# Two small negations moved from VectorE to GpSimd, router weights spread over steps, paired exponentials in the last attention group

### Which function is being tuned?

```python
x = x + 0.5 * ffn(layernorm(x))       # ffn below
x = x + attn(layernorm(x))            # 16 heads of 8, rope, softmax over 2048 keys
x = x + 0.5 * ffn(layernorm(x))

def ffn(h):
    probs = softmax(h @ router_w + router_b)
    topw, topi = top_k(probs, 4);  topw = topw / sum(topw)
    c = sum(one_hot(topi, 16) * topw[..., None], axis=2)       # 2048 x 16
    for e in range(16):
        acc += (gelu(h @ w1[e] + b1[e]) @ w2[e] + b2[e]) * c[:, e, None]
    return acc
```

### What was edited?

Four things are changed. After the reduction to `mx`, GpSimd forms the negated maxima's rounded part and residue in three operations, where VectorE had two; TensorE then waits for GpSimd. In block 0 of both feed-forward phases the weights of blocks 1 to 3 are transposed in steps 1, 4 and 7, and the two copies by ScalarE take one step each; these weights are stored to DRAM by GpSimd's queue. TensorE's first step waits for the comparisons that last read `logit` in PSUM, and no longer for the finished weights. From step 5 of the last attention group an exponential takes two heads (128x1024) from a pair of banks, one pair of them in the free slot of the ring. `BESIDE_SCORES` goes from 3 to 4.

```diff
-            s_at, s_rd, s_o = sem("acc_transposed"), sem("rden"), sem("o")
+            s_at, s_o = sem("acc_transposed"), sem("o")
...
+        s_compared = sem("compared_with_threshold")
+        TRANSPOSE_AT, SPREAD_COPY = (1, 4, 7), (2, 5, 8)
...
                 for dst, src in ((wqk[:], "wqk"), (wv[:], "wv")):
                     sp.dma_start(dst, dram[src]).then_inc(s_ahead, 16)
                 sp.wait_ge(s_ahead, 16 * 2)
-            for b in range(NB):
-                sp.wait_ge(s_cT, b + 1)
-                sp.dma_start(c_scratch[b], cT[:, b * BLK:(b + 1) * BLK]).then_inc(s_c_stored, 16)
-            sp.wait_ge(s_c_stored, 16 * NB)
-            sp.sem_inc(s_c_all[0], 16)
+            sp.wait_ge(s_cT, 1)
+            sp.dma_start(c_scratch[0], cT[:, 0:BLK]).then_inc(s_c_all[0], 16)
+            sp.wait_ge(s_c_all[0], 16)
 
             def load_late():
                 k_scratch, q_scratch = scratch
...
                     load_late()
                 if u % HALVES or by_tensor_engine(b, u):
                     return
+                if u == 0:
+                    sp.wait_ge(s_c_stored, 16 * (NB - 1))
                 sp.wait_ge(s_gc, b * UNITS + u - 6)
                 row = c_scratch[b, e] if isinstance(b, int) else c_scratch[bass.ds(b, 1), e].squeeze(0)
                 sp.dma_start(c_all[:, e % 4, :], row.partition_broadcast(P)).then_inc(s_c_all[e % 4], 16)
...
                 nc.gpsimd.tensor_copy(onehot[0:2 * E, :], onehot_in).then_inc(s_tables, 1)
                 pool.wait_ge(s_small, 16 * 5)
                 nc.gpsimd.tensor_copy(identr[:], ident[:]).then_inc(s_tables, 1)
+            def store_weights():
+                for b in range(1, NB):
+                    pool.wait_ge(s_cT, b + 1)
+                    pool.dma_start(c_scratch[b], cT[:, b * BLK:(b + 1) * BLK]).then_inc(s_c_stored, 16)
+
             if not first:
+                store_weights()
                 for b in range(NB - 1):
                     store(pool, b, s_out)
                 pool.wait_ge(s_out, 16 * (NB - 1))
...
                 pool.wait_ge(s_c2, 1)
                 for c, m in AFTER_ROUTING:
                     split_low(c, m)
+                store_weights()
 
         @block.scalar
         def _(act):
...
                 act.wait_ge(s_down, b * UNITS + u + 1)
                 nc.scalar.copy(gh[:, u % 4, :], gc[:, u % 4, :]).then_inc(s_ghi, 1)
                 if isinstance(b, int) and b == 0:
-                    if u + 1 < NB:
-                        copy_c2T(u + 1)
-                        copy_cT(u + 1)
-                    if u == TURN - 1:
-                        act.wait_ge(s_c_stored, 16 * NB)
+                    if u in SPREAD_COPY:
+                        copy_c2T(SPREAD_COPY.index(u) + 1)
+                    if u - 1 in SPREAD_COPY:
+                        copy_cT(SPREAD_COPY.index(u - 1) + 1)
                 elif u == 1:
+                    act.wait_ge(s_c_stored, 16 * (NB - 1))
                     copy_acc(b - 1)
 
             def copy_acc(b):
...
                 n = ts.stop - ts.start
                 thr = top8[:, ts, TOPK - 1:TOPK].to_broadcast([P, n, E])
                 nc.vector.tensor_tensor(gt[:, ts, :], LOGIT[part][:, ts, :], thr, ALU.is_gt)
-                ch.link(nc.vector.tensor_tensor(eq[:, ts, :], LOGIT[part][:, ts, :], thr, ALU.is_equal))
+                nc.vector.tensor_tensor(eq[:, ts, :], LOGIT[part][:, ts, :], thr, ALU.is_equal).then_inc(s_compared, 1)
+                dve.wait_ge(s_compared, part + 1)
                 nc.vector.tensor_tensor_scan(cs[:, ts, :].rearrange(flat), first_e[:, ts, :].rearrange(flat),
                                              eq[:, ts, :].rearrange(flat), 0.0, ALU.mult, ALU.add)
                 ch.link(nc.vector.tensor_reduce(tot[:, ts], gt[:, ts, :], AX_X, ALU.add))
...
             def step(b, u):
                 last = isinstance(b, int) and b == NB - 1
                 if isinstance(b, int) and (b, u) == (0, 0):
-                    pe.wait_ge(s_c2, len(PARTS))
+                    pe.wait_ge(s_compared, len(PARTS))
                 if not (last and u + LEAD >= UNITS):
                     mids(b, u + LEAD)
                     if (u + LEAD) % HALVES == 0 and by_tensor_engine(b, u + LEAD):
                         spread((u + LEAD) // HALVES)
                 e, half = u // HALVES, u % HALVES
-                if isinstance(b, int) and b == 0 and u + 1 < NB:
-                    transpose_weights(u + 1)
+                if isinstance(b, int) and b == 0 and u in TRANSPOSE_AT:
+                    transpose_weights(TRANSPOSE_AT.index(u) + 1)
                 if u == 0:
                     pe.wait_ge(s_acc, b + 1)
                     for n, b2 in enumerate((b2h, b2l)):
...
                     mm = nc.tensor.matmul(acc[:], wp[:, w], gp[:, u % 4, :], start=False,
                                           stop=(u == UNITS - 1 and n == 2))
                 mm.then_inc(s_down, 1)
-                if u == 3:
-                    if isinstance(b, int) and b == 0:
-                        pe.wait_ge(s_c2T, NB)
-                    else:
-                        transpose_y(b - 1)
+                if u == 3 and not (isinstance(b, int) and b == 0):
+                    transpose_y(b - 1)
 
             def transpose_y(b):
 
...
+    PAIRED_FROM = 5
...
     PROJECT_FROM = {0: 1, 6: 2, 12: 3, 18: 4}
     VALUES_FROM = 4
     BEFORE_MAXIMA = 8
-    BEFORE_SCORES, BESIDE_SCORES = 4, 3
+    BEFORE_SCORES, BESIDE_SCORES = 4, 4
     BEFORE_FEED_FORWARD = 4
 
     with ExitStack() as ctx:
...
-        mx = sb("mx", [P, HG * TPB])
+        mx, mneg = sb("mx", [P, HG * TPB]), sb("mneg", [P, TPB, HG])
...
 
             for G in range(NGR):
                 group(G, G, 0)
+
+        def paired(G, s):
+
+            return isinstance(G, int) and G == NGR - 1 and s >= PAIRED_FROM
+
+        def rows_joinable(G):
+
+            return len(BY_GPSIMD) + 2 * G + 2
+
+        def score_pair(pair):
+
+            return ring[:, LAST_ACC] if pair == 0 else st_ps[:, 0:2]
 
         def exists(G):
 
...
                     pool.wait_ge(s_gstored[n - 1], 48)
                 nc.gpsimd.tensor_tensor(g_lo[:], raw[:, 0, :], f32(g_hi[:]), ALU.subtract).then_inc(s_glo, 1)
 
+            mf = mfull[:].rearrange("p t (h r) -> p t h r", r=QUAD)
+            mq = mx[:].rearrange("p (h t) -> p t h", t=TPB)
+            pool.wait_ge(s_init, 2)
+            for G in range(NGR):
+                pool.wait_ge(s_mm, G + 1)
+                if G:
+                    pool.wait_ge(s_st, rows_unit(G - 1) + 1)
+                nc.gpsimd.tensor_scalar(mf[:, :, :, ROW_M], mq, -1.0, None, ALU.mult)
+                ch.link(nc.gpsimd.tensor_scalar(mneg[:], mq, -1.0, None, ALU.mult))
+                ch.link(nc.gpsimd.tensor_tensor(mf[:, :, :, ROW_M + PLANES], mneg[:],
+                                                f32(mfull[:]).rearrange("p t (h r) -> p t h r", r=QUAD)[:, :, :, ROW_M],
+                                                ALU.subtract))
+
         @block.scalar
         def _(act):
             def copy_rows(G):
...
             def group(G, k, it):
                 for s in range(STEPS):
                     T = G * STEPS + s
+                    if paired(G, s):
+                        for pair in range(PAIRS):
+                            act.wait_ge(s_st, score_unit(G, s, 2 * pair + 1) + 1)
+                            act.wait_ge(s_pv, 2 * (T - DEEP + 1))
+                            nc.scalar.activation(probs[:, 2 * (T % DEEP) + pair, :].rearrange("p (n c) -> p n c", c=BLK),
+                                                 score_pair(pair), ACT.Exp, scale=SCALE).then_inc(s_exp, 2)
+                        continue
                     for head in range(HG):
                         if s == 1 and k and head == 2:
                             copy_acc(G - 1)
...
             def reduce_max(G, k, u, bank):
                 V = G * MU + u
                 if u == 0:
-                    wait(dve, s_mm, G * 3 - 3)
+                    wait(dve, s_mm, G - 1)
                 dve.wait_ge(s_mx, V + 1)
                 pair, t, c = max_unit(u)
                 part = mpart[:, k % 2].rearrange("p (h t) c -> p h t c", t=TPB)
...
 
             def negate_max(G, k):
                 dve.wait_ge(s_red, G * MU + MU)
+                if G:
+                    dve.wait_ge(s_pool, rows_joinable(G - 1))
                 nc.vector.tensor_reduce(mx[:], mpart[:, k % 2], AX_X, ALU.max).then_inc(s_mm, 1)
-                dve.wait_ge(s_mm, G * 3 + 1)
-                if G:
-                    dve.wait_ge(s_st, rows_unit(G - 1) + 1)
-                mf = mfull[:].rearrange("p t (h r) -> p t h r", r=QUAD)
-                mq = mx[:].rearrange("p (h t) -> p t h", t=TPB)
-                if isinstance(G, int) and G == 0:
-                    dve.wait_ge(s_init, 2)
-                nc.vector.tensor_scalar(mf[:, :, :, ROW_M], mq, -1.0, None, ALU.mult).then_inc(s_mm, 1)
```

(18 more changed lines are left out.)

### What did one profiled run look like?

One profiled execution on the slowest core, in us unless ns is written; L12 is line 12 of the kernel. 1 busy time (PEld: TensorE's weight loads), 2 busy tenths in 40 slices (PEclk: granted clock), 3 DMA queues, 4 the chain that ended last, 5 costly groups with the idle time before them and its releaser, 6 DMA issues. The chain is left out here.

```text
span 1114.2 us, 23027 instructions
## 1 busy us (share of the span) xinstructions
PE 1080.0 (97%) x8302; PEld 598.5 (54%) x8302; DVE 1004.5 (90%) x1408; ACT 927.2 (83%) x1664; POOL 49.2 (4%) x37
## 2 busy tenths in 40 slices
PE   8899999999999999999999999999999979999998
PEld 4587777855444344443434443444334447787876
DVE  6699898989999999999999999999995477898987
ACT  5788888842699999999999999999999767888886
POOL 5200000025100000000000000000000000000000
PEclk9999999999999999999999999999999999999999
DMA  8133322467100000000000000000000002233231
GB/s 216 39 92 93 92 87 85 142 210 256 39 12 1 11 11 11 1 11 11 11 1 11 11 11 1 12 11 1 1 2 1 1 2 64 93 103 95 94 99 53
DMA packets 38046, 58.51 MB, mean 53 GB/s; under 512 B 3808, under 2 KB 13152, under 8 KB 37920
## 3 DMA queue, kind: packets, MB, share of 16 engines
q1 hardware_dynamic: 37040, 56.05, 16.5%
q0 software_dynamic: 240, 0.79, 0.2%
q10 hardware_dynamic: 672, 0.42, 0.1%
HBM read 49.64 MB, written 9.70 MB: 53 GB/s over the span
## 5 line engine op out<-in xcount | busy, mean ns | idle before, releaser
L1121 DVE TENSOR_REDUCE at_mpart<-at_ring_ps 128x2 f32<-128x1024 f32 x512 | 582.5, 1217 | 6.6 <-PE at_ring_ps L1275 5.0
L1105 ACT ACTIVATE stage<-at_st_ps 128x512 f32<-128x512 f32 x1024 | 546.4, 597 | 42.0 <-PE at_st_ps L1299 25.6
L1299 PE MATMUL at_st_ps<-qm,kr 32*128 32x512 f32 x1024 | 323.7, 495 | 0.0
L1309 PE MATMUL at_acc_ps<-stage,at_v 128*9 128x256 f32 x4096 | 316.7, 381 | 6.4 <-ACT at_acc_s L1039 6.4
L1299 PEld LDWEIGHTS at_st_ps<-qm,kr 32*128 32x128 f32 x1024 | 159.0, 181 | 209.6 <-ACT stage L1105 145.9
L1275 PE MATMUL at_ring_ps<-kr,qm 32*128 32x512 f32 x1024 | 255.4, 495 | 1.6 <-DVE at_mpart L1121 1.6
L390 ACT ACTIVATE f_g<-f_mid_ps,b 128x512 f32<-128x512 f32 x256 | 177.0, 692 | 57.3 <-PE f_mid_ps L703 57.1
L558 DVE TENSOR_TENSOR f_gc<-f_g,f_c_all 128x512 f32<-128x512 f32 x236 | 163.3, 692 | 30.5 <-ACT f_g L390 15.2
L569 DVE TENSOR_TENSOR f_gl<-f_gc,f_gh 128x512 fp32r<-128x512 f32 x256 | 176.7, 690 | 0.3
L405 ACT CAST f_gh<-f_gc 128x512 fp32r<-128x512 f32 x256 | 156.4, 611 | 1.3 <-DVE f_gc L558 1.3
L1309 PEld LDWEIGHTS at_acc_ps<-stage,at_v 128*9 128x9 f32 x4096 | 61.3, 88 | 132.5 <-issue 70.9
(11 more groups left out here) (195 smaller groups left out, 583.5 us busy)
## 6 DMA issues: line engine op xcount, KB each, us to landing
f_c_all<-c_scratch SPq DMA_DIRECT2D x118, 256.0 KB, 3.1
stage<-in_w SPq DMA_DIRECT2D x8, 512.0 KB, 8.2
kr<-k_scratch SPq DMA_DIRECT2D x16, 256.0 KB, 4.0
qm<-q_scratch SPq DMA_DIRECT2D x16, 256.0 KB, 2.6
stage<-in_rope SPq DMA_DIRECT2D x4, 512.0 KB, 7.9
k_scratch<-stage SPq DMA_DIRECT2D x6, 256.0 KB, 3.0
q_scratch<-at_by_gpsimd_hi SPq DMA_DIRECT2D x6, 256.0 KB, 2.5
x_tok<-in_x SPq DMA_DIRECT2D x4, 256.0 KB, 6.1
```

Source lines behind the costliest of these rows:

```text
L1105: nc.scalar.activation(probs[:, 2 * (T % DEEP) + head // 2, head % 2 * BLK:(head % 2 + 1) * BLK], st_ps[:, n % SCORES, :], ACT.Exp, scale= ...
L1121: nc.vector.tensor_reduce(part[:, 2 * pair:2 * pair + 2, t, c], ring[:, bank], AX_X, ALU.max).then_inc(s_red, 1)
L1299: nc.tensor.matmul(st_ps[:, n % SCORES, :], kr[rows, g, s * P:(s + 1) * P], qm[g][rows, :], start=True, stop=True).then_inc(s_st, 1)
L1309: mm = nc.tensor.matmul(acc[QUAD * h:QUAD * h + VW, at:at + HALF], v[:, s, g * HG + h, :], probs[:, 2 * ((G * STEPS + s) % DEEP) + h // 2, ...
```

### How long did it take before?

| | before |
|---|---|
| time, median of 3 (lowest, highest) | 1115.46 us (1114.84, 1115.65) |
| the profiled execution: its time, its span | 1116.16 us, 1114.2 us |
| PE (TensorE) busy | 1080.0 us, 97% |
| DVE (VectorE) busy | 1004.5 us, 90% |
| ACT (ScalarE) busy | 927.2 us, 83% |
| POOL (GpSimd) busy | 49.2 us, 4% |
| 128x1024 maximum reductions | 512, 582.5 us busy, mean 1217 ns |
| 128x512 exponentials | 1024, 546.4 us busy, mean 597 ns |

### What happened to the run time?

The kernel needs nearly the same time, 0.35% less.

The changed kernel takes 1111.28 us (median of 7 runs, 1110.81 to 1111.91) against 1114.84 us (median of 7) before: a ratio of 0.9965, 95% interval 0.9955 to 0.9975. It is faster by 3.6 us, where 10.96 us (1115.46 to 1104.5) were forecast. The profiled executions have spans of 1109.5 and 1114.2 us, 4.7 us apart.

The account below looks back on a forecast made before the run. VectorE was taken to bound attention, TensorE to carry the feed-forward gains to the end. 5 (attention) + 2 (last group) + 6 (feed-forward phases) = 13 us, 2 us kept back: 1104.5 us predicted, between 1100 and 1110.5.

Parts of the forecast that it names:

- VectorE was the bound of attention, so that 0.36 us less of it in each of 15 groups would bring 5 us: Attention: VectorE, busy 99.41 of 100 us, loses two negations, about 0.36 us a group, 5.4 us over 15 groups; taken as 5.
- GpSimd's three operations take 0.8 to 0.9 us and come in time: Group maxima: three dependent GpSimd operations take 0.8 to 0.9 us against VectorE's 0.4; nearly 0.7 us slack makes lateness cheap.
- The last group gains 2 us, because two pairs of banks end ScalarE's waits: Last attention group: ScalarE idles 0.66 us a step; two pairs of banks give back some 0.2 us in 11 steps, 2 us.
- The second feed-forward phase gains 4 us, two by the earlier start and two by the spread copies: Second feed-forward phase: first step about 2 us earlier, no longer awaiting finished weights; one ScalarE copy a step saves 2 us.
- The first feed-forward phase gains 2 us: First feed-forward phase: one copy a step keeps ScalarE near TensorE's 1.4 us a step in steps 0 to 3, saving 2 us.
- kept back 2 us: Whole kernel: 2 us held back from the sum for TensorE's low clock after pauses and steps that ScalarE bounds next.
- A term that was put at nothing without a reason: Attention: `BESIDE_SCORES` from 3 to 4, a fourth unread product beside the scores; the prediction gave it no cost.

### Why was the prediction wrong?

**VectorE was the bound of attention, so that 0.36 us less of it in each of 15 groups would bring 5 us: this step failed, and it is the main cause of the small gain.** Over 14 groups attention gained 0.73 us. The negations were sized a little low (from the start of the reduction to `mx`, the last one of a group's maxima, to the next reduction VectorE now needs 0.44 us less), but what failed is that the saving would come off the group whole. VectorE was busy 99.4% of the time, but ScalarE, at 93.6% on average, was full in one part of each group: from the copy of the joined queries to the copy of the accumulator it ran 6.35 us without a gap. TensorE, which works in order, got its score banks and the accumulator back at that pace, and the maximum products for VectorE came no earlier. Before, the pair of products for the ninth 128x1024 reduction behind it was complete 9.52 us after the start of the `mx` reduction (at 369.95 us), and VectorE asked for it at about 9.63 (370.06, by its pace of 1.131 us): the other chain was only 0.1 us shorter. So a VectorE that is 0.44 us earlier waits there: it gives back 0.40 us within ten reductions, and the group shrinks by 0.05 us. The runs show it from both sides: with the accumulator's copy cut to 32 columns, the move of the negations is worth 6.1 us over 14 groups (526.48 to 520.40 us) and 6.5 us of time (1112.64 to 1106.10); with the full copy, 0.8 us over 14 groups (526.47 to 525.68).

The Trainium skill's page Perfetto Trace Analysis says under Optimization Strategy to find the gaps of the most-contended engine in the regime of interest and what blocks there. By that rule this trace of before shows nothing to find: VectorE's only wait on another engine from 322 to 850 us was 0.2 us. The second chain could be seen only on ScalarE, which ran 6.39 us without a gap at the same border (362.36 to 368.75), and it came to light as 4.0 us of waits on TensorE after the change.

**GpSimd's three operations take 0.8 to 0.9 us and come in time: this held.** They took 0.81 us, from 362.18 to 362.99, and TensorE's joining of the maxima to the queries began 1.34 us after the start of the `mx` reduction, before 1.33. That GpSimd didn't hold the group is shown by the kernel with GpSimd's negations and the short copy, where the same GpSimd work let a group run in 37.17 us.

**The last group gains 2 us, because two pairs of banks end ScalarE's waits: the size held, at 1.60 us, the reason only in part.** The 11 steps with paired exponentials took 26.04 us (867.71 to 893.75), before 28.07 (866.57 to 894.64): 2.03 us less. ScalarE's waits in them fell only from 4.88 to 4.24 us. The other 1.4 us come from the exponentials themselves: where ScalarE has no gaps, one of 1024 columns starts 0.97 to 0.99 us after the last, and two single ones took 1.06 us (16 in 8.53 us). That the sum came near 2 us all the same is luck. The five steps ahead of the paired ones took 0.45 us more than before, 0.24 of it for a fourth unread product. These are readings of two traces; no run has the pairing alone.

**The second feed-forward phase gains 4 us, two by the earlier start and two by the spread copies: held, at 3.79 us.** TensorE's first down product (the first into `acc` that needs VectorE's residue) comes 22.49 us after the phase's first VectorE work, before 24.44: 1.95 us earlier. The next five steps took 8.70 us from there (919.43 to 928.13), before 11.71 (922.29 to 934.00): 3.01 us less. From step 5 to step 11, with the last transposition in step 7 and its copies in steps 8 and 9, 1.13 us are given back, so the spread schedule was worth 1.9 us. TensorE's clock wasn't the same in the two traces, which the prediction hadn't counted on: before, the granted clock was 0.50 from 918 to 922 us, beside pauses of 1.59 and 1.46 us; after, it was 0.70 from 909 to 914 us, ahead of the steps, and 1.00 from 916 on. Its share looks small: step 0, the one that ran at the lower clock before, is 0.61 of the 3.01 us, and steps 1 and 2, at 1.00 in both, are 2.74. Why the clock fell at different places isn't settled, and no run has these edits one by one.

**The first feed-forward phase gains 2 us: this step failed too, by its sign.** It became 0.31 us longer. The spread schedule is worth 1.2 us where the clock stays up: with four unread products (products whose result nobody uses) in TensorE's pause of step 0 the phase took 192.72 us, before 193.90. Without them 1.49 us were lost to the clock. The change takes the transposition out of step 0, so TensorE's wait for VectorE's first residue grows from 1.64 to 2.10 us, and the granted clock, 1.00 before, was 0.50 in the window from 42 to 44 us. In the kernel with the negations on VectorE and the short copy, where that pause came out at 1.67 us without an added product, the clock stayed at 1.00 and the phase took 192.19 us. Its code up to attention is that of the changed kernel, so whether the clock falls here can differ from execution to execution. I had kept back 2 us for the clock and for steps that ScalarE bounds, but had put them against the whole sum and not against this phase.

The Trainium skill gives the two paces in TensorE: Matmul & The Clock Gate, section "Wait — 56ns, not 53.3ns?": starts of products of 512 columns are 426.7 ns apart cold and 215.7 ns warm. The traces agree on the first (0.42 to 0.43 us) and show 0.23 to 0.24 us for the second, which is the one to reckon with here.

**A term that was put at nothing without a reason:** `BESIDE_SCORES` from 3 to 4, a fourth unread product beside the scores. It lengthened three half steps of the first attention group by 0.69 us together, nearly all of that group's 0.70 us, and the last group by 0.24 us. GpSimd's negations aren't the cause: with them back on VectorE the first group took 40.40 us, with them on GpSimd 40.41. With three products again that group was no shorter (41.20 us), because in that run TensorE's clock fell there to 0.50.

The terms together: -0.73 - 1.60 - 3.79 + 0.31 + 0.70 + 0.41 = -4.7 us between the profiled executions, against 13 in the sum and 11 forecast. The medians are 3.6 us apart; the profiled execution of before, at 1116.16 us, lay above its median.

### What carries over to other kernels?

An engine that is busy 99% of the time is a bound by no more than its distance to the next chain: before taking work off it, measure in one period how long after a fixed mark the other engines deliver what it will ask for, and take the smaller of the saving and that distance (0.1 us here, not 0.36). Two chains of equal length hide each other's price, so test the removal of both together: one at a time they were worth 0.0 and 0.8 us here, together 6.1. When work is moved away from ahead of a wait, look at what the longer pause does to TensorE's granted clock, and compare it with a pause that is filled. And when a term comes out at the forecast size, look at whether it came by the way forecast: the paired exponentials saved ScalarE's own time more than its waits.

### What did the runs show of the hardware?

- TensorE's granted clock stood at 1.00 after pauses of 1.64 us (the kernel before), 1.67 us (negations on VectorE with the short copy of the accumulator), and 1.21 us (the filled one), and fell after pauses of 2.09, 2.10 and 2.12 us in the other three (the changed kernel, the negations put back alone, the short copy alone; 0.57 as the mean from 40 to 44 us in each). It also fell, to 0.71 from 290 to 292 us and 0.50 from 292 to 294 us, in the changed kernel with the filled pause and three unread products a half step, behind a pause of 1.09 us that the five other kernels have in the same place, where their clock stayed at 1.00. One of the five is the kernel before, which has three products too. The length of the last pause alone doesn't settle it.
- VectorE's first subtraction of the first phase, two SBUF inputs of 128x512, took 1.97 us instead of 0.69 while a GpSimd subtraction of 2.37 us ran (37.03 to 39.40 us), and ended 0.55 us after it. In the six traces it took 1.54 to 2.01 us, and ended 0.54 to 0.56 us after GpSimd's each time. The Trainium skill's GPSIMD Engine Reference, under Specifications, has the two engines share SBUF interfaces, with contention for VectorE instructions with two SBUF inputs; the trace agrees. The short GpSimd operations of the change ran beside reductions that read PSUM, and the mean of these reductions stayed at 1217 ns.
